# Second-layer keys and values projected between the last routing steps, with a finer mix of maxima and combines

## What was changed

Keys of batches 0 and 1 are projected before the transposes and before the ranks of the last routing step, from other banks of PSUM; their splits on ScalarE and VectorE are put between the steps of the routing. The contexts of batches 2 and 3 get slots of their own in the memory that layer 0's exponentials leave free, and are loaded once its last values product is done. All four batches' keys and values are then projected ahead of the experts, and the store of batch 3's keys moves ahead of the wait for the scatter. In the prologue of layer 1's attention the combines of batch 2 and the first maxima alternate in smaller pieces, and four combines of the last batch move from its main loop into the prologue; the other four take every second head.

```diff
--- before.py
+++ after.py
@@ -119,6 +119,7 @@
         parts1 = view(r3, 0, 3072).bitcast(BF16).rearrange("p (r t c k) -> p r t c k", r=2, t=3, c=C)
         resid1 = view(r3, 3072, 2048).rearrange("p (r c k) -> p r c k", r=2, c=C)
         ctx1 = view(r2, 0, 2048).rearrange("p (r c k) -> p r c k", r=2, c=C)
+        ctx_slot = [ctx1[:, b] for b in range(2)] + [view(arena, 22528 + 1024 * r, 1024).rearrange("p (c k) -> p c k", c=C) for r in range(2)]
         gate1 = view(r2, 0, 2048).rearrange("p (t f) -> p t f", t=TT)
         gated1 = view(r3, 2832, 512).rearrange("p (t f) -> p t f", t=QT)
         partsq = view(r3, 3456, 1536).bitcast(BF16).rearrange("p (t c k) -> p t c k", t=3, c=C)
@@ -305,6 +306,7 @@
 
         LATE = B - 1
         LATE_HEADS = {"xT": 0, "q": 2, "g": 4}
+        LATE_PICK = {0: 4, 2: 5, 4: 6, 6: 7}
         LATE_NORM = {8: 0, 9: 1, 10: 2, 11: 3, 12: 4, 13: 5, 14: 6, 15: 7}
         SUM_HEAD = (2, 11)
         SUM_STEPS = {1: 0, 3: 1, 6: 2, 7: 3}
@@ -346,7 +348,7 @@
             if u == B + LATE:
                 return ps[:, 7, :].rearrange("p (c k) -> p c k", c=C), q_parts[:, r, 0], q_resid[:, r], q_parts[:, r]
             if u < B:
-                return ps[:, 4 + 2 * r:6 + 2 * r, :], parts1[:, r, 0], resid1[:, r], parts1[:, r]
+                return ps[:, 2 * r:2 * r + 2, :], parts1[:, r, 0], resid1[:, r], parts1[:, r]
             return ps[:, 2 + r, :].rearrange("p (c k) -> p c k", c=C), q_parts[:, r, 0], q_resid[:, r], q_parts[:, r]
 
 
@@ -473,7 +475,7 @@
                 sp.dma_start(dst, d[src].rearrange("(c p) n -> p c n", p=P)).then_inc(S["ld"], 16)
 
             def load_ctx1(b):
-                sp.dma_start(ctx1[:, b % 2], d["ctx1"][:, b, :].rearrange("(c p) k -> p c k", p=P)).then_inc(ctx1_ld[b % 2], 16)
+                sp.dma_start(ctx_slot[b], d["ctx1"][:, b, :].rearrange("(c p) k -> p c k", p=P)).then_inc(ctx1_ld[b % 2], 16)
 
             def load_weights(n, e, r):
                 sp.dma_start(wgu[:, r], d["gu"][e]).then_inc(w_ld[r], 16)
@@ -484,15 +486,16 @@
 
             load_ctx1(0)
             load_ctx1(1)
+            sp.wait_ge(LAYERS[0]["pv_mm"], B * GROUPS)
+            for b in range(2, B):
+                sp.wait_ge(ctx1_ld[b % 2], 16)
+                load_ctx1(b)
             sp.wait_ge(R["lg_mm"], ROUTES)
             sp.dma_start(wo[:], d["wo1"].rearrange("(c p) n -> p c n", p=P)).then_inc(ld_o, 16)
             for n in range(RING):
                 load_weights(n, n, n)
             store_split(0)
             store_split(1)
-            for b in range(2, B):
-                sp.wait_ge(S["v_mm"], b - 1)
-                load_ctx1(b)
             for r in range(2):
                 sp.wait_ge(s_st[r], 16)
             for r in range(2):
@@ -501,10 +504,10 @@
                 for half in range(2):
                     load_stacks(1, r, half, "k")
             store_split(2)
+            store_split(3)
             sp.wait_ge(R["scat"], 16 * PICKS)
             for n in range(RING):
                 load_tokens(n, n)
-            store_split(3)
             sp.wait_ge(R["passes"], 1)
             with sp.Fori(1, E // RING) as i:
                 for k in range(RING):
@@ -935,50 +938,46 @@
             main(lambda stage: logits(2) if stage == -1 else ranks(2) if stage == -2 else None)
 
 
-            flip_route(ROUTES - 1)
-            logits(ROUTES - 1)
-            ranks(ROUTES - 1)
-
             def counts():
                 pe.wait_ge(R["mask"], ROUTES + 1)
                 for k, m in enumerate((mask, mask_p)):
                     for t in range(TT):
-                        last = pe.matmul(ps[0:1, 2, k * E:(k + 1) * E], onesb[:, 0:1], m[:, t, :], start=(t == 0), stop=(t == TT - 1))
+                        last = pe.matmul(ps[0:1, 4, k * E:(k + 1) * E], onesb[:, 0:1], m[:, t, :], start=(t == 0), stop=(t == TT - 1))
                 last.then_inc(R["cnt_mm"], 1)
 
-
-            def split_bank(u):
-                if u >= 2:
-                    pe.wait_ge(S["r"], u - 1)
-                return 4 + 2 * (u % 2)
-
-            pe.wait_ge(S["ld"], 16 * 4)
             def values1(b):
                 for k in range(KT):
                     if k % 2 == 0 and b:
                         pe.wait_ge(S["v"], 2 * (b - 1) + k // 2 + 1)
                     for c in range(C):
-                        last = pe.matmul(ps[:, k // 2, (k % 2) * D:(k % 2 + 1) * D], ctx1[:, b % 2, c, k * P:(k + 1) * P], wv1[:, c, :],
+                        last = pe.matmul(ps[:, 6 + k // 2, (k % 2) * D:(k % 2 + 1) * D], ctx_slot[b][:, c, k * P:(k + 1) * P], wv1[:, c, :],
                                          start=(c == 0), stop=(c == C - 1))
                 last.then_inc(S["v_mm"], 1)
 
             def keys1(b):
                 pe.wait_ge(ctx1_ld[b % 2], 16 * (b // 2 + 1))
-                bank = split_bank(b)
+                if b >= 2:
+                    pe.wait_ge(S["r"], b - 1)
                 for half in range(C):
                     for c in range(C):
-                        last = pe.matmul(ps[:, bank + half, :], wk1[:, c, half * P:(half + 1) * P], ctx1[:, b % 2, c, :],
+                        last = pe.matmul(ps[:, 2 * (b % 2) + half, :], wk1[:, c, half * P:(half + 1) * P], ctx_slot[b][:, c, :],
                                          start=(c == 0), stop=(c == C - 1))
                 last.then_inc(S["mm"], 1)
 
-            pe.wait_ge(R["lg_read"], 2 * ROUTES)
-            for pair in range(B // 2):
-                keys1(2 * pair)
-                keys1(2 * pair + 1)
-                if pair == 0:
-                    counts()
-                values1(2 * pair)
-                values1(2 * pair + 1)
+            pe.wait_ge(S["ld"], 16 * 4)
+            keys1(0)
+            flip_route(ROUTES - 1)
+            logits(ROUTES - 1)
+            keys1(1)
+            ranks(ROUTES - 1)
+            pe.wait_ge(LAYERS[0]["misc_read"], MISC[0][B - 1, "out"] + 1)
+            values1(0)
+            values1(1)
+            counts()
+            for b in range(2, B):
+                keys1(b)
+            for b in range(2, B):
+                values1(b)
 
             def flip_tokens(n, r, k):
                 for c in range(C):
@@ -1021,6 +1020,7 @@
                         pe.wait_ge(M["y"], n - 3)
                     down(r, k % 2).then_inc(M["y_mm"], 1)
 
+            pe.wait_ge(R["lg_read"], 2 * ROUTES)
             pe.wait_ge(S["r"], B)
             pe.wait_ge(S["v"], 2 * B)
             pe.wait_ge(R["passes"], 1)
@@ -1086,15 +1086,17 @@
             queries(0)
             gates(0)
             flip_batch(1)
-            first_maxima(0, 3)
+            first_maxima(0, 2)
             queries(1)
+            first_maxima(2, 4)
             gates(1)
-            first_maxima(3, 6)
+            first_maxima(4, 8)
             flip_batch(2)
-            first_maxima(6, 10)
+            first_maxima(8, 9)
             queries(2)
+            first_maxima(9, 13)
             gates(2)
-            first_maxima(10, NH + LEAD)
+            first_maxima(13, NH + LEAD)
             pe.wait_ge(S["gate"], LATE)
             pe.wait_ge(S["r"], B + LATE)
             pe.wait_ge(S["v"], 2 * B)
@@ -1288,6 +1290,7 @@
 
 
             copy_route(ROUTES - 1)
+            split1_high(0)
             act.wait_ge(R["top"], ROUTES)
             act.activation(exps, top, ACT.Exp).then_inc(R["exps"], 1)
 
@@ -1296,14 +1299,18 @@
                 act.wait_ge(S["v_mm"], b + 1)
                 for i in range(2):
                     act.activation(V1[:, b, 2 * i:2 * i + 2, :, 0:HD],
-                                   ps[:, i, :].rearrange("p (s h f) -> p s h f", s=2, h=NH), ACT.Copy).then_inc(S["v"], 1)
-
-            for pair in range(B // 2):
-                for b in (2 * pair, 2 * pair + 1):
-                    split1_high(b)
-                    split1_mid(b)
-                values1(2 * pair)
-                values1(2 * pair + 1)
+                                   ps[:, 6 + i, :].rearrange("p (s h f) -> p s h f", s=2, h=NH), ACT.Copy).then_inc(S["v"], 1)
+
+            split1_mid(0)
+            split1_high(1)
+            split1_mid(1)
+            values1(0)
+            values1(1)
+            for b in range(2, B):
+                split1_high(b)
+                split1_mid(b)
+            for b in range(2, B):
+                values1(b)
 
             def store(n, i, k):
                 act.wait_ge(M["y"], n + 1)
@@ -1696,8 +1703,8 @@
                             if b and h == OUT_HEAD:
                                 residual(b - 1)
                             if lay == 1 and b == 0:
-                                if h < TOPK:
-                                    combine(LATE, h, h + 1)
+                                if h in LATE_PICK:
+                                    combine(LATE, LATE_PICK[h], LATE_PICK[h] + 1)
                                 if h == min(LATE_NORM):
                                     ch.settle()
```

(29 more changed lines are left out.)

## What the kernel has to compute

```python
...
probs = softmax(x @ gate_weight.T)
top_val, top_idx = lax.top_k(probs, TOP_K)            # 8 picks of each token
...
xs = x[tok]                                           # tokens sorted by expert
gu = lax.ragged_dot(xs, jnp.swapaxes(gate_up_proj, 1, 2), group_sizes)
gate, up = jnp.split(gu, 2, axis=-1)
y = lax.ragged_dot(silu(gate) * up, jnp.swapaxes(down_proj, 1, 2), group_sizes)
out = jnp.zeros_like(x).at[tok].add(y * w[:, None])
...
x = rmsnorm(hidden_states, norm_w)                    # layer 1
q = (x @ wq.T).reshape(B, L, NH, HD)
k = (memory_tokens @ wk.T).reshape(B, M, NH, HD)
v = (memory_tokens @ wv.T).reshape(B, M, NH, HD)
attn = softmax(where(mask, einsum('blhd,bmhd->bhlm', q, k) * scale, -inf))
out = einsum('bhlm,bmhd->blhd', attn, v) @ wo.T
return sigmoid(x @ wg.T) * out
```

## Baseline

| what | value |
|---|---|
| time, median of 3 runs | 782.06 us (781.56 to 789.18) |
| profiled execution, its time and its span | 783.44 us, 781.7 us |
| busy, share of the span | TensorE 81%, VectorE 65%, ScalarE 30%, GpSimd 21% |
| chain that ended last | PE 44%, DVE 16%, DMA 15%, SyncE's queue 12%, issue 5%, POOL 4%, ACT 2% |
| 281 to 327 us: TensorE busy, granted clock, DMA share | 34.22 us, 0.87, 0.87 |
| first transposes of tokens of the experts | 326.90 us, after 5.18 us of waiting for the loaded tokens |
| one scatter, issue to landing, from 255 to 320 us | min 2.4, median 2.5, max 7.2 us |
| 528 to 562 us: TensorE, VectorE, GpSimd busy, granted clock | 11.90, 25.06, 26.38 us, 0.60 |
| 562 to 587 us: TensorE, VectorE, GpSimd busy, granted clock | 20.75, 19.11, 9.45 us, 0.64 |
| 587 to 604 us: TensorE, VectorE busy, granted clock | 16.98, 15.30 us, 0.56 |

### One profiled run, no edit

One profiled execution on the slowest core, in us unless ns is written; L12 is line 12 of the kernel. 1 busy time (PEld: TensorE's weight loads), 2 busy tenths in 40 slices (PEclk: granted clock), 3 DMA queues, 4 the chain that ended last, 5 costly groups with the idle time before them and its releaser, 6 DMA issues.

```text
span 781.7 us, 11944 instructions
## 1 busy us (share of the span) xinstructions
PE 634.7 (81%) x3862; PEld 377.8 (48%) x3862; DVE 504.7 (65%) x1284; ACT 235.0 (30%) x356; POOL 167.4 (21%) x197
## 2 busy tenths in 40 slices
PE   3769488999987567699999999434389899998998
PEld 3344113443544334588888888322133344444555
DVE  5578896878776654255555565556879768774521
ACT  2223205555564012311111111010114456485210
POOL 3073300000037777000000000777730000000000
PEclk9989657999998769899999999755665999999999
DMA  7529296696342259978888888636620686000000
GB/s 208 149 82 161 102 151 238 82 285 135 145 143 101 101 175 270 255 216 264 257 265 263 258 261 267 184 103 157 155 68 18 72 195 90 6 2 1 1 27 28
DMA packets 100588, 116.15 MB, mean 149 GB/s; under 512 B 11480, under 2 KB 91452, under 8 KB 99004
## 3 DMA queue, kind: packets, MB, share of 16 engines
q1 hardware_dynamic: 81084, 86.18, 44.4%
q0 software_dynamic: 6144, 16.79, 7.1%
q10 hardware_dynamic: 13312, 12.59, 5.0%
HBM read 71.19 MB, written 44.04 MB: 147 GB/s over the span
## 4 chain that ended last, share of the span: by engine, by line
PE 44%; DVE 16%; DMA 15%; SPq 12%; issue 5%; POOL 4%; ACT 2%; POOLq 0%; DVEq 0%; ACTq 0%
PE ps L993 7%; SPq L399 7%; DVE r L1620 6%; PE ps L794 6%; DMA arena<-xs_d 6%; PE ps L829 5%; PE ps L810 5%; PE ps L999 4%; PE ps L1118 3%; PE ps L1131 3%; DMA arena<-parts_d 3%; PE ps L986 2%; POOL arena L654 2%; PE ps L857 2%; PE ps L841 2%
## 5 line engine op out<-in xcount | busy, mean ns | idle before, releaser
L1620 DVE TENSOR_REDUCE r<-ps 128x1 bf16<-128x257 f32 (+2 forms) x384 | 172.5, 508 | 36.4 <-PE ps L794 33.4
L1233 ACT ACTIVATE arena<-ps 128x1024 f32<-128x1024 f32 x128 | 131.0, 1023 | 128.5 <-PE ps L810 127.0
L794 PE MATMUL ps<-arena 96*128 96x512 bf16 (+1 forms) x256 | 108.1, 465 | 29.5 <-DVE r L1620 19.6
L654 POOL DMA_INDIRECT arena<-ys_d,arena x64 | 66.4, 1038 | 195.7 <-DMA ys_d<-arena 176.4
L628 POOL DMA_INDIRECT xs_d<-xn,posi x64 | 65.3, 1021 | 148.7 <-issue 148.4
L993 PE MATMUL ps<-arena 128*96 128x192 f32 x512 | 95.7, 330 | 0.1
L829 PE MATMUL ps<-arena 128*17 128x256 f32 x1152 | 89.6, 399 | 4.7 <-ACT r L1242 4.7
L810 PE MATMUL ps<-arena 98*128 98x256 bf16 x512 | 84.3, 291 | 2.9 <-DMA arena<-r 2.9
L993 PEld LDWEIGHTS ps<-arena 128*96 128x96 f32 x512 | 79.4, 165 | 0.8 <-issue 0.4
L794 PEld LDWEIGHTS ps<-arena 96*128 96x128 bf16 (+1 forms) x256 | 25.9, 103 | 86.3 <-DVE r L1620 69.6
L810 PEld LDWEIGHTS ps<-arena 98*128 98x128 bf16 x512 | 46.0, 103 | 44.6 <-issue 28.6
(11 more groups left out here) (212 smaller groups left out, 717.1 us busy)
## 6 DMA issues: line engine op xcount, KB each, us to landing
arena<-parts_d SPq DMA_DIRECT2D x96, 128.0 KB, 5.2
xs_d<-xnT SPq DMA_DIRECT2D x12, 1024.0 KB, 9.8
arena<-in_gu SPq DMA_DIRECT2D x64, 192.0 KB, 3.1
arena<-xs_d SPq DMA_DIRECT2D x64, 192.0 KB, 3.7
ys_d<-arena ACTq DMA_DIRECT2D x64, 192.0 KB, 3.8
arena<-parts_d SPq DMA_DIRECT2D x96, 64.0 KB, 5.5
arena<-in_dn SPq DMA_DIRECT2D x64, 96.0 KB, 3.5
parts_d<-arena SPq DMA_DIRECT2D x6, 768.0 KB, 3.7
```

Source lines behind the costliest of these rows:

```text
L654: pool.indirect_dma_start(yg[:, t % QT, j, :], None, results, bass.IndirectOffsetOnAxis(ap=gidx[:, t, j:j + 1], axis=0), bounds_check=resu ...
L794: pe.matmul(ps[:, 4 + m % 2, :], Qst[b % 2][0:rows, h, t * P:(t + 1) * P], Kst[b % 2][0:rows, h, :], start=True, stop=True).then_inc(A["mx ...
L1233: act.activation(probs[:, n % 8].rearrange("p (a t) q -> p a (t q)", a=2), ps[:, 2 * (n % 2):2 * (n % 2) + 2, :], ACT.Exp, scale=SCALE).th ...
L1620: dve.tensor_reduce(negm[:, b % 2, t, seg, h:h + 1], ps[:, 4 + m % 2, lo:hi], AX.X, ALU.max, negate=True).then_inc(A["mx_red"], 1)
```

## Forecast, written ahead of the run

The prediction took SyncE's queue, then the scatter, to bound the experts' start, and VectorE and the gathers to bound the second attention's prologue. 782 - 5 - 3 = 774 us, range 768 to 779.

## Timing with the edit

The edit saved 1.1% of the run time.

The changed kernel took 777.03 us (median of 6 runs, 771.97 to 787.26), the kernel before 782.2 us (median of 6, 780.85 to 789.18). The ratio of the two is 0.9887, 95% interval 0.9844 to 0.9930, or 8.8 us of 782.2 (5.5 to 12.2); it leaves out the two slowest runs of the changed kernel as disturbed, while the medians of all six runs lie only 5.2 us apart. The profiled execution took 778.14 us.

What follows compares the result with a forecast made beforehand.

Steps and rivals of the forecast that it cites:

- The idle time of TensorE: Before the last transposes it takes batch 0's key projection; the 4.49 us wait for the last mask takes batch 1's.
- VectorE's extra subtraction: In the last routing step: 1.2 us of added VectorE work, claimed to fall in its own wait for the ranks.
- the feared way to a slower kernel: VectorE, waiting for the new split, delays scatter and later maxima some 10 us, giving 792 us; chance 0.04 for over 1% slower.
- The start of the experts: 281 to 327 us: the expert loop waits for SyncE's queue; earlier keys gain 5 us, until the scatter becomes the bound.
- the end of the scatter: Rival bound on the token loads: last issue at 310.44 us, a landing 2.5 us in the median, up to 7.2.
- a request at 314 to 316 us: SyncE's queue: stacks end near 313.5, token loads start at 314 to 316 us, when the scatter has landed.
- The prologue: 528 to 587 us, second attention: VectorE and the gathers bound; two heads of maxima go ahead of batch 2's combines, 3 us.
- their last gather: In the second attention's prologue: batch 2's last gather still holds its norms, so only 3 us are counted.
- The first heads: Heads after the second attention's prologue: run at half the TensorE clock and gain little from fewer combines.
- one term in its place: The first stretch, 281 to 327 us, up to the experts' start: 5 us gained.
- the other term: The second stretch, 528 to 587 us, the second attention's prologue: 3 us gained.
- the two wrong steps of the second term: Second attention: 3 us gained in the prologue before the scores, and little gained in the heads after it.

## Review

### Why the prediction was right in time, and where a step of it failed

**The main cause.** Projecting the first two batches' keys during the last routing step lets SyncE issue the key stacks 8.6 us earlier, counted from the first scatter (66.4 us after it instead of 75.0), and so the experts start 4.5 us earlier (95.6 instead of 100.0). With this part alone the kernel ran at 0.9930 of the time before (5.5 us, interval 3.4 to 7.6). The other 3 us come from the first eight heads of the second attention: with the new mix of the prologue alone the ratio was 0.9962 (3.0 us, interval 0.3 to 5.7), and these heads took 13.5 us instead of 16.3. Together that is 8.5 us, beside 8.8 us (0.9887) for the change. The forecast was 774 us, 8 us less than before; the median came to 777.0.

**The idle time of TensorE: as said.** The forecast put the two key projections into TensorE's waits for the last norms and the last mask. Half of the 9.47 us that two of them took before is 4.74 us, a little more than the wait of 4.49 us that was to hold the second; there they took 4.35 and 3.65 us, and 0.44 and 1.05 us of the waits were left. The positions of the last tokens began 1.05 us after their mask (282.38 to 283.43 us), 1.14 before, so VectorE's extra subtraction cost nothing, and the feared way to a slower kernel did not come up.

**The start of the experts: right in size, by another path.** The forecast took 5 us: the stacks end some 5 us sooner, the tokens are asked for 3 to 5 us sooner, and then the end of the scatter bounds them. The scatter did take over from SyncE's queue, and the token loads waited 5.7 us for it. But a request at 314 to 316 us leaves the last scatter, issued at 310.44, at most 5.6 us to land, and after the change it took 7.0. So the tokens were asked for only 1.1 us sooner (91.4 us after the first scatter instead of 92.5). That step failed. The other 3.4 us came from a term that the forecast left as it was, the time from that request to the tokens' landing: 7.43 us before, right behind the last stacks and a store, and 4.07 us after the change, 5.7 us behind them. So the size was partly luck.

What the forecast did not name is the DMA rings, in which stacks, scatter, stores and tokens share the same engines. Without the last 16 scatters the loads were asked for at once behind the two key stores and landed only after 12.6 us, and the experts started no earlier than before the change (100.2 us, one trace). With the two stores moved behind the token loads, these landed after 2.64 us and the experts started after 93.5 us; with the stores ahead it was 94.0 to 96.7 us in four executions. So moving the fourth batch's store ahead of the tokens, which the forecast passed over, may cost something, but how much is not shown. The Trainium skill's page "DMA: Bandwidth & Descriptors", section "Queues, rings and completion order", says that on each DMA engine descriptors are consumed in ring order and that the engine takes turns between queues by packets. The traces agree with the first in the main: the same loads landed after 12.61, 4.85, 4.07, 4.70 and 2.77 us where they were asked for 0.05, 4.8, 5.7, 6.3 and 8.2 us behind the issue of the stores. The turns by packets no run here shows.

**The prologue: the size right, the place wrong.** The forecast counted 3 us before the first scores, since two heads of maxima were drawn ahead of the last combines of batch 2. That step failed. From the first transposes to the first scores the kernel took 260.0 us before and 260.8 after. Two things took it back. The norms of batch 2 were held not by their last gather, as forecast, but by VectorE itself, which was still at the maxima drawn ahead and combined the last pick at 557.16 us without a wait; the last combine ended at 557.9 us before and at 558.0 after, though the gathers had begun 1.6 us earlier (486.59 against 488.21). And the gate projection of batch 2, 3.62 us at half clock, now stands between the maxima on TensorE and made VectorE wait 3.15 us. With most of that projection left out, the wait was 0.59 us and the first scores came after 257.9 us.

**The first heads: where the 3 us came from.** The forecast said that they "run at half the TensorE clock and gain little from fewer combines". This failed too: they gained 3.4 us, 16.3 to 12.9. Two things changed in them, and the runs do not fully part them. One is VectorE. With a combine in each head it takes 1.98 us a head at 1.2 GHz before the change, and as much at 2.4 GHz in the run with the keys moved and the old prologue; with one in every second head it takes 1.6 us at 2.4 GHz (two heads from 590.00 to 593.18). The other is TensorE's clock. The later ones of these heads, which also hold a product with the values, took TensorE 2.81 us each at 1.2 GHz before (597.28 to 600.09) and 1.54 us at 2.4 GHz after (595.40 to 596.94), and the clock was 1.2 GHz for some 15 us after the first scores before the change and for about 3 us after it.

Over the five profiled executions with four combines in the heads, the rise came 3, 3, 9, 9 and 12 us after the first scores, and the eight heads took 12.9, 12.9, 13.5, 13.5 and 14.5 us. With the four moved combines put back into the first heads, and everything else as changed, the rise came after 12 us and the heads took 15.0 us. At a like clock, then, the combines are worth some 0.6 us of the 3.4, and the larger part goes with the earlier clock. What sets the moment of the rise, and whether fewer combines bring it forward, was not settled. The Trainium skill's page "TensorE: Matmul & The Clock Gate", section "What's actually happening", says that "the default state is throttled, and activity releases the throttle"; the rows agree in so far as the clock stood at 0.50 after the waits of the prologue and at 1.00 once the heads ran on. They do not bear it out in two places, and there the measurement decides: before the change the clock stayed at 0.50 for 15 us in which TensorE is counted busy nearly throughout, and in the run with the old prologue it rose about 5 us after the first scores, fell back about 8 us after them, and rose again after 15.

So the forecast time came near with one term in its place, reached by another path, and the other term earned elsewhere; the two wrong steps of the second term made up for each other, which was luck.

### What to carry to other kernels

When a queue that issues in order is relieved by moving work earlier, ask what else stands in the same DMA rings: here 8.6 us of earlier issue became 4.5 us, of which 1.1 us is an earlier request for the tokens and 3.4 us a quicker landing. When two engines feed each other, an operation put between small pieces on one engine is a wait on the other: 3.62 us of matmuls between maxima cost 3.15 us of VectorE. And look for the pace of each engine in a loop at either clock: a combine in each head held the first heads at 1.98 us at 1.2 GHz and at 2.4 GHz alike.

### What the runs showed of the hardware that was not expected

The reads of the key stacks, 24 of 128 KB, kept the DMA engines busy at some 127 GB/s (119 to 138 GB/s from 301 to 323 us, where the last 16 scatters were left out), while the key stores and token loads behind them ran at 385 GB/s on the same engines. Nearly all packets of both were under 2 KB (6900 of 6968 from 292 to 332 us), so a profile's packet sizes did not tell the two apart. In the eight profiled executions the first scatter began between 224.7 and 231.4 us though the code before it is the same, a spread larger than either part of the gain; single traces had to be compared stage by stage. TensorE was busy 15.98 of 16 us after its first scores in the kernel before and still kept 1.2 GHz for most of it.
